# A hybrid block in float32: the row statistics of the feed-forward stage made three groups ahead, in other slots of three engines

## The edit

The statistics of a group's rows are made three groups ahead, in other slots. In group g, VectorE's `e_rows(g+2)`, `e_rows_2` and `e_rows_3` stood in slots 0, 1 and 2; now the same instructions for g+3 stand in slots 4, 5 and 7. GpSimd's power moves from slot 1 to slot 5. ScalarE still normalises the rows of g+2 in group g, but in slots 1 and 2 with two tiles each, where slot 2 had all four. The first group of a stage does the old work in the old slots and the new work as well, since no group before it did that. The count `n_after` (groups still to come) rises to 3, so that four groups instead of two are written out behind the loop of the second stage. TensorE's order is the same as before.

```diff
# GpSimd
-            def e_group(g, par, n_after, beside=None):
+            def e_group(g, par, n_after, beside=None, first=False):
...
-                    if p == 1 and n_after > 1:
+                    if first and p == 1:
                         e_power(g + 2)
+                    if p == 5 and n_after > 2:
+                        e_power(g + 3)
...
-                e_group(g0 + 0, 0, 2)
-                e_group(g0 + 1, 1, 2)
-                with pool.Fori(1, NG // 2 - (2 if k == 0 else 1)) as i:
-                    e_group(g0 + 2 * i, 0, 2)
-                    e_group(g0 + 2 * i + 1, 1, 2)
...
+                e_group(g0 + 0, 0, 3, first=True)
+                e_group(g0 + 1, 1, 3)
+                with pool.Fori(1, NG // 2 - 2) as i:
+                    e_group(g0 + 2 * i, 0, 3)
+                    e_group(g0 + 2 * i + 1, 1, 3)
+                for j in range(4):
+                    e_group(g0 + NG - 4 + j, j % 2, 3 - j, m_first if k == 0 else None)
# ScalarE
-            def e_rows(k, g):
+            def e_rows(k, g, some=range(G4)):
                 act.wait_ge(s["f_nm"], g + 1)
                 reached(act, s["f_tr"], g)
-                for t in range(G4):
+                for t in some:
...
-                    if p == 2 and n_after > 1:
+                    if first and p == 2:
                         e_rows(k, g + 2)
+                    if not first and p in (1, 2) and n_after > 1:
+                        e_rows(k, g + 2, (2 * p - 2, 2 * p - 1))
# VectorE
-                    if p == 1 and n_after > 1:
+                    if first and p == 1:
                         e_rows_2(g + 2)
-                    if p == 2 and n_after > 1:
+                    if first and p == 2:
                         e_rows_3(g + 2)
+                    if p == 5 and n_after > 2:
+                        e_rows_2(g + 3)
+                    if p == 7 and n_after > 2:
+                        e_rows_3(g + 3)
...
-                    if p == 0 and n_after > 1:
+                    if first and p == 0:
                         e_rows(k, g + 2)
+                    if p == 4 and n_after > 2:
+                        e_rows(k, g + 3)
```

More of the change, by code:

```diff
@@ L1805, in experts @@
                 e_weigh(k, g0 + 0, -1, 0, 0)
[L1807 to L1817, removed]
+                e_group(k, g0 + 0, 0, True, 3, 0)
+                e_group(k, g0 + 1, 1, False, 3, 0)
+                with dve.Fori(1, NG // 2 - 2) as i:
+                    e_group(k, g0 + 2 * i, 0, False, 3, i)
+                    e_group(k, g0 + 2 * i + 1, 1, False, 3, i)
+                for j in range(4):
+                    e_group(k, g0 + NG - 4 + j, j % 2, False, 3 - j, NG // 2 - 2 + j // 2, m_first if k == 0 else None)
             experts(0)
```

## The computation

```
x = x + attention(layernorm(x))
x = x + ffn(layernorm(x))
x = x + state_space(layernorm(x))
x = x + ffn(layernorm(x))
```

```
xn     = (x - mean(x)) / sqrt(var(x) + 1e-5)
shared = swiglu(xn @ sw1 + sb1) @ sw2 + sb2
cw     = the two largest of softmax(xn @ gate_w + gate_b), the others 0
routed = sum over e of cw[e] * (swiglu(xn @ rw1[e] + rb1[e]) @ rw2[e] + rb2[e])
```

## Baseline

| | |
|---|---|
| time, median of 3 runs | 1527.11 us |
| time of the profiled execution | 1529.21 us |
| its span | 1527.4 us |
| TensorE (PE) busy | 1427.4 us, 93% |
| VectorE (DVE) busy | 1128.1 us, 74% |
| ScalarE (ACT) busy | 901.4 us, 59% |
| GpSimd (POOL) busy | 755.1 us, 49% |
| granted TensorE clock, mean | 0.996 |

### One profiled run, no edit

How to read it: one execution, slowest core, us unless ns; L and a number is a source line. 1 busy time by engine, 2 the same in 40 slices (tenths; PEclk the granted TensorE clock), 3 DMA queues, 4 the chain that set the end, 5 groups by cost and what they waited for, 6 DMA issues and landing times. The chain is left out here.

```text
span 1527.4 us, 28374 instructions
## 1 busy us (share of the span) xinstructions
PE 1427.4 (93%) x7836; PEld 1178.1 (77%) x7836; DVE 1128.1 (74%) x3201; ACT 901.4 (59%) x1773; POOL 755.1 (49%) x802
## 2 busy tenths in 40 slices
PE   4999999999999999998999999999998999999998
PEld 3888888887777777775878788778776777777776
DVE  5677776667777777776777877877666777777775
ACT  3555555566766766767555455545435667666665
POOL 1130000015666666664545554554565666666565
PEclk9999999999999999999999999999999999999999
DMA  6000000003322322212011101101102233233132
GB/s 166 13 2 0 0 0 0 0 3 110 112 81 86 111 66 100 111 57 111 1 56 57 57 1 56 56 15 42 57 1 112 79 110 124 74 113 124 70 118 76
DMA packets 42267, 96.49 MB, mean 63 GB/s; under 512 B 4499, under 2 KB 24394, under 8 KB 41162
## 3 DMA queue, kind: packets, MB, share of 16 engines
q1 hardware_dynamic: 37964, 92.95, 17.4%
q10 hardware_dynamic: 4222, 2.60, 0.6%
HBM read 90.68 MB, written 4.85 MB: 63 GB/s over the span
## 5 line engine op out<-in xcount | busy, mean ns | idle before, releaser
L384 POOL TENSOR_TENSOR kl<-AF,kh 128x512 fp32r<-128x512 f32 x288 | 371.4, 1290 | 229.8 <-ACT kh L676 229.7
L1521 DVE SCALAR_TENSOR_TENSOR PS<-PS,b1n,AF 128x512 f32<-128x512 f32 x256 | 193.8, 757 | 114.6 <-ACT AF L667 110.7
L288 PE MATMUL PS<-AR,w1h 128*128 128x512 f32 x576 | 234.7, 408 | 18.6 <-DVE AF L1536 17.2
L667 ACT ACTIVATE AF<-PS,b1n 128x512 f32<-128x512 f32 x288 | 197.4, 686 | 90.5 <-PE PS L290 90.4
L290 PE MATMUL PS<-AR,w1l 128*128 128x512 f32 x576 | 227.5, 395 | 0.0
L289 PE MATMUL PS<-AR,w1h 128*128 128x512 f32 x576 | 227.1, 394 | 0.0
L676 ACT ACTIVATE kh<-AF 128x512 fp32r<-128x512 f32 x288 | 181.3, 630 | 58.8 <-PE PS L290 46.0
L1536 DVE TENSOR_TENSOR AF<-PS,AF 128x512 f32<-128x512 f32 x256 | 176.9, 691 | 10.8
L288 PEld LDWEIGHTS PS<-AR,w1h 128*128 128x128 f32 x576 | 108.2, 188 | 68.9 <-DVE AF L1536 43.3
L290 PEld LDWEIGHTS PS<-AR,w1l 128*128 128x128 f32 x576 | 108.4, 188 | 25.7
L288 PE MATMUL PS<-kh,w2h 128*128 128x512 f32 x288 | 122.7, 426 | 4.9 <-POOL kl L384 4.8
(11 more groups left out here) (273 smaller groups left out, 3127.6 us busy)
## 6 DMA issues: line engine op xcount, KB each, us to landing
AF<-cw_rows SPq DMA_DIRECT2D x128, 512.0 KB, 5.6
AF<-decay_rows SPq DMA_DIRECT2D x8, 2048.0 KB, 7.2
X<-in_L_attn_a_Q_dram SPq DMA_DIRECT2D x8, 512.0 KB, 4.1
out_dram<-X SPq DMA_DIRECT2D x16, 256.0 KB, 2.3
AF<-in_L_ffn_rw_dram ACTq DMA_DIRECT2D x1, 1024.0 KB
AF<-in_L_ffn_rw_dram ACTq DMA_DIRECT2D x1, 512.0 KB
cw_rows<-cwT SPq DMA_DIRECT2D x32, 16.0 KB
AF<-in_L_attn_b_W_in_dram ACTq DMA_DIRECT2D x1, 384.0 KB
```

Source lines behind the costliest of these rows:

```text
L288: pe.matmul(dst, ah, bh, start=start, stop=False)
L384: pool.tensor_tensor(gl[:, o, :], gw[:, p % 3, :], fp(gh[:, o, :]), ALU.subtract).then_inc(s["f_lo"], 1)
L667: act.activation(sil[:, o, :], PS[:, 2 * o, :], ACT.Silu, bias=b1[:, ORD[p], 0:1]).then_inc(s["f_s"], 1)
L1521: m = dve.scalar_tensor_tensor(gw[:, 0, :] if p == 0 else h, h, b1[:, ORD[p], 1:2], sil[:, o, :], ALU.add, ALU.mult)
```

## Timing with the edit

The kernel now needs 3.1% less time.

| | before | after |
|---|---|---|
| time, median of 4 runs | 1526.82 us | 1479.28 us (1478.38 to 1481.32) |
| ratio | | 0.9689, 95% interval 0.9677 to 0.9701 |
| span of the profiled execution | 1527.4 us | 1477.3 us |
| TensorE busy | 1427.4 us (93%) | 1400.9 us (95%) |

The change saves 47.5 us, 3.1%. The forecast was 1486 us with a range of 1479 to 1501, so the direction was as forecast and the gain was larger than said.

A forecast was written before the change was run, and what follows sets the result against it. TensorE was taken as the bound, losing about 1.7 us per steady group. Savings of 20.9, 19.8 and 1.2 less 0.4 give 41.5 us: 1529.2 to 1487.7, less 2.1 for the median, 1486 us; range 1479 to 1501.

The forecast's parts named there:

- The bound and the standstill: TensorE, busy 93%, bounds the kernel; a stall-free group lasts 21.40 us, so about 1.7 us of each steady group is standstill.
- The chain through three engines: VectorE's statistics, GpSimd's power, VectorE's `fnm`, then ScalarE's normalisations and silu: all standstill, about 1.7 us per group, goes back to it.
- The split of the tiles: ScalarE, slots 1 and 2: two tiles cost 0.83 us in each, a silu at most 0.2 us later; cost nothing.
- The statistics in slots 4 and 5: VectorE: 1.4 us fit into 1.58 us idle ahead of two multiplications; cost nothing, or 1.4 us per group without that idle time.
- The bias in slot 7: VectorE's `fnm`, held by GpSimd's subtraction: multiplication 0.33 us late, 0.28 us room left; cost 0.1 us a group, at most 0.5.
- the first rival: VectorE slot 7: `fnm` held a whole 1.30 us subtraction, costing 0.5 us a group; about 1496, up to 1500 us; chance 0.18.
- The power in slot 5: GpSimd: 1.01 us ahead of the low parts for slots 7 and 8; cost nothing, about 0.4 us of room left.
- The slower rival: GpSimd's power waits in slot 5 for `fve`, delaying low parts; with 3 us lateness about 1549 us; chance 0.03.
- second stage, 13 groups: Steady groups of the second stage fall from 23.11 to 21.50 us each, saving 20.9 us.
- first stage, 12 groups: Steady groups of the first stage fall from 23.15 to 21.50 us each, saving 19.8 us.
- group 13 of the first stage: Needs no new statistics and profits, but has state-space work beside it: saves 1.2 us, bounds 0 and 1.8.
- the two first groups: Each stage's first group keeps old stalls and makes a second set of statistics: 0.2 us each, bounds nothing and 1.4.

The follow-up runs named there:

- the first kernel: The changed kernel with VectorE's bias (`fnm`) made in slot 6 instead of slot 7, nothing else; 1478.19 us, ratio 0.9688.

## Looking back

### Why the prediction was right, and where it was off

**The bound and the standstill.** TensorE was the bound, and the next to last group was a good measure of a group without stalls: 20.04 us and the work it lacks gave 21.40 us, which is 0.13 us too much. The floor of a steady group shows itself as 21.27 us once nothing is left (bias from PSUM, or in slot 6). The difference lies in the set of transposes (0.44 us to the next start instead of 0.47) and in a restart of about 0.1 us in the group that I took for clean.

**The chain through three engines.** Right, and shown by parts: the statistics three groups ahead in the old slots take off 1.1 us per group, and the new slots another 0.65.

**The split of the tiles.** I had costed it at nothing, and it is nothing in the changed kernel (1480.67 against 1479.28 us). Without the earlier bias, dividing the tiles over later slots does harm.

**The statistics in slots 4 and 5.** Costed at nothing; the record shows no idle time of TensorE over thirteen groups.

**The bias in slot 7.** The step that I sized worst in its parts. I let the multiplication behind it start 0.33 us late and said that this would leave 0.28 us of room. It was held for a whole subtraction, as the first rival said: its silu ended at 1239.75 + 0.69 = 1240.44, and the multiplication started at 1241.09, 0.65 us later, where 0.04 us were usual before. So it was 0.61 us late, and 0.11 us of room were left. The rival's price of 0.5 us a group did not come either, since it made the multiplication 0.99 us late. It put the bias's own 0.15 us behind the hold, 1.45 us in all; from the bias's start to the multiplication's it is 1.17 us. The multiplication was also needed 0.1 us later than in its sum, and the chain steps behind it took 0.1 us less. I took 0.10 us a group for the hold; the run with the bias from PSUM says 0.07 us. That the price nearly fits while the lateness is off by a factor of two is luck.

The Trainium skill (page "SBUF — State Buffer", section "Who interferes with whom") says that a VectorE instruction with two SBUF inputs contends with a GpSimd instruction that reads SBUF, and that the loser waits for the whole instruction. The trace agrees in its first half: 1215 ns with two such inputs, 152 ns with one. For the second half the runs go further, and the measurement decides: one subtraction in the changed kernel (the bias ends at 1241.17, the subtraction at 1241.14), but 3.23 us over three GpSimd instructions with the second power.

**The power in slot 5.** As said: the room of 0.4 us for the output product of slot 8 is 1241.56 - 1241.14 = 0.42 us. It is also what makes that place sensitive: with the bias out of the way a second power of 1 us costs 0.5 us a group (21.74 us against 21.27).

**The slower rival.** I had named GpSimd's queue as the way to a slower kernel and priced it by its low parts. The queue can do it, but mostly through the hold of the bias (40 of 54 us) and less through the low parts: one more power made the kernel 0.4% slower than before.

**The sum.** By terms, in the profiled executions:

| term | forecast | measured |
|---|---|---|
| second stage, 13 groups | 20.9 | 300.47 - 277.34 = 23.1 |
| first stage, 12 groups | 19.8 | 277.75 - 257.07 = 20.7 |
| group 13 of the first stage | 1.2 | 24.89 - 22.18 = 2.7 |
| the two first groups | -0.4 | 49.31 - 49.38 = -0.1 |
| the last group of all | 0 | 22.3 - 21.45 = 0.9 |

The first two terms are 3.1 us short, because I set a steady group at 21.50 us where the means are 21.33 and 21.42. Group 13 was mis-sized by 1.5 us: I read only the share of its standstill that the other groups had, and all of its longer stalls belonged to the same chain. The last group's difference isn't the change's. All 0.9 us lie in the last 7 us of the execution before, where the granted clock was at its lower level (the 0.51 below) and the last matmuls and transposes took up to twice as long; the same ones ran at a clock of 1.00 after:

```profile
1521.00:1527.00 6.00, 2.26 (x7) 1.09 (x6) 0.69 (x1) 0.60 (x1) 0.00 (x0) 0.51 0.16 44
```

The sum is 47.3 us against 41.5. The range came out too tight on its lower side, since I gave the floor of a group only 0.1 us of error downwards.

### What to carry to other kernels

Read the bound engine's pace from a stretch that lacks the suspected work; here it gave the floor, and with it the gain, to 0.13 us per round. When a small result is late for three engines at once, try to make it one round earlier before reordering around it: that gave 1.1 us a group here, where new slots gave 0.65 and the split of the tiles nothing or a loss. Ask of each consumer, the transposes too, where it stands, before moving a piece behind others. And look at what a moved instruction will meet on the other engines: the bias lasted eight times its work beside GpSimd's subtractions, and in one run over twenty times. Before a median is read for 2 us, compare the granted clocks of the executions.

### What the runs showed of the hardware

A VectorE instruction of 128x4 with two SBUF inputs took 150 ns with GpSimd idle and mostly 1.21 to 1.25 us beside GpSimd's subtractions (median 1215 ns over all 32); with one of the inputs in PSUM, 151 to 164 ns in all 26 groups beside the same subtractions. Arriving during a GpSimd instruction it came in after that one in one kernel (0.70 us) and after three in another (3.23 us), in 25 of 26 groups each. In both, GpSimd's instructions follow each other without a gap in the record, and the next in line had its last input from ScalarE before: in the first kernel the rows' low part, started at 1279.26, had it at 1278.06. What decides between the two was not settled.

TensorE's granted clock fell to its lower level (0.57 over 4 us) just after a standstill of 1.04 us in two groups of the kernel with two tiles in slots 2 and 3, and matmuls of 512 columns then started 0.42 to 0.43 us apart instead of 0.23. In ten other groups of the same stage, with a standstill of 0.96 to 1.04 us, it did not fall.
